# Expert stage of an audio transformer: the two GpSimd multiplies replaced by VectorE reads of PSUM and a second Relu on ScalarE

**Profile.** One profiled execution on the slowest core, in us unless ns is written; L12 is line 12 of the kernel. 1 busy time (PEld: TensorE's weight loads), 2 busy tenths in 40 slices (PEclk: granted clock), 3 DMA queues, 4 the chain that ended last, 5 costly groups with the idle time before them and its releaser, 6 DMA issues.

```text
span 679.1 us, 8644 instructions; the slowest of 8 cores (672.8 to 679.1 us)
## 1 busy us (share of the span) xinstructions
PE 507.2 (75%) x2784; PEld 296.6 (44%) x2784; DVE 494.5 (73%) x1031; ACT 357.4 (53%) x764; POOL 382.7 (56%) x381
## 2 busy tenths in 40 slices
PE   0447326268534389997798999886998997999994
PEld 0213103134212145664455656554565664666664
DVE  4432999788989998999987989999798527531211
ACT  0136565545553676675547686653753444444441
POOL 3050464822343827659655687775767755666662
PEclk9999999999999999997959999986999899999998
DMA  4610621110030000000000000000000000000000
GB/s 105 108 56 0 187 93 47 47 46 1 5 114 9 0 2 0 1 2 1 0 1 2 13 5 1 2 1 0 1 9 10 1 1 0 2 17 3 0 1 17
DMA packets 8984, 15.47 MB, mean 23 GB/s; under 512 B 2378, under 2 KB 6346, under 8 KB 8810
## 3 DMA queue, kind: packets, MB, share of 16 engines
q1 hardware_dynamic: 8940, 14.93, 8.4%
HBM read 13.75 MB, written 1.18 MB: 22 GB/s over the span
## 4 chain that ended last, share of the span: by engine, by line
DVE 43%; PE 32%; ACT 7%; POOL 7%; issue 6%; DMA 2%; SPq 1%; DVEq 0%; POOLq 0%; ACTq 0%
PE bank L571 13%; PE bank L604 9%; DVE ee L1120 7%; DVE q L975 5%; DVE ee L1139 4%; POOL ee L875 3%; DVE pat L975 3%; DVE uring L974 2%; PE bank L588 2%; DVE lring L975 2%; DVE th L975 2%; DVE xq L975 2%; PE bank L516 1%; DVE rmax L1094 1%; DVE pf L974 1%
## 5 line engine op out<-in xcount | busy, mean ns | idle before, releaser
L840 POOL TENSOR_TENSOR uring<-uring,lring 128x384 f32<-128x384 f32 x96 | 116.0, 1208 | 99.6 <-DVE uring L974 97.0
L604 PE MATMUL bank<-w,uring 128*128 128x192 f32 x576 | 123.6, 354 | 0.0
L843 POOL TENSOR_TENSOR uring<-uring,lring 128x384 f32<-128x384 f32 x96 | 115.3, 1202 | 7.5
L571 PE MATMUL bank<-tT,w1h 128*128 128x384 f16 x384 | 98.0, 338 | 9.5 <-ACT lring L755 8.0
L604 PEld LDWEIGHTS bank<-w,uring 128*128 128x128 f32 x576 | 95.6, 197 | 17.1 <-issue 16.4
L571 PE MATMUL bank<-tT,w1l 128*128 128x384 f16 x384 | 97.1, 336 | 0.0
L975 DVE TENSOR_SCALAR lring<-lring 128x384 f32<-128x384 f32 x96 | 39.9, 416 | 74.6 <-ACT lring L755 74.6
L755 ACT ACTIVATE lring<-bank,lift 128x384 f32<-128x384 f32 x96 | 55.9, 582 | 56.9 <-POOL uring L843 28.1
L683 ACT ACTIVATE uring<-bank 128x384 f32<-128x384 f32 x96 | 47.2, 491 | 65.5 <-PE bank L571 65.3
L875 POOL TENSOR_SCALAR ee<-ee,rs 128x187 f32<-128x187 f32 x96 | 47.1, 510 | 46.9 <-DVE rs L1126 46.9
L1120 DVE SCALAR_TENSOR_TENSOR ee<-ee,consts,q 128x187 f32<-128x187 f32 x144 | 71.5, 561 | 0.0
(11 more groups left out here) (197 smaller groups left out, 981.7 us busy)
## 6 DMA issues: line engine op xcount, KB each, us to landing
lring<-in_w SPq DMA_DIRECT2D x4, 768.0 KB, 4.8
uring<-in_w SPq DMA_DIRECT2D x4, 768.0 KB, 5.3
w<-in_w SPq DMA_DIRECT2D x1, 2304.0 KB, 14.6
x<-in_x SPq DMA_DIRECT2D x8, 192.0 KB
ee<-in_wqk SPq DMA_DIRECT2D x1, 960.0 KB, 9.2
out<-res SPq DMA_DIRECT2D x8, 96.0 KB
x<-in_x SPq DMA_DIRECT2D x8, 88.5 KB
ai<-recip SPq DMA_DIRECT2D x1, 480.0 KB, 5.0
```

Source lines behind the costliest of these rows:

```text
L571: last = mm(ps[:, 0:COLS], w[:, col:col + 128], T[:, j, :], start=n == 0, stop=n == 4)
L604: last = mm(o, slot_cols(u[t3 % RING][:, :], s), w2[:, t3, :], start=False, stop=t3 == TILES - 1, skip_group_check=True)
L840: G.tensor_tensor(u[t % RING][:], u[t % RING][:], lin[t % LRING][:], ALU.mult).then_inc(d_half.sem, 1)
L843: G.tensor_tensor(u[t % RING][:], u[t % RING][:], wb[t % LRING][:], ALU.mult).then_inc(d_act.sem, 1)
```

**Old kernel.**

| | before |
|---|---|
| median of 3 runs | 678.17 us (676.89 to 679.4) |
| profiled execution, span of the slowest core | 679.1 us |
| spans of the 8 cores | 672.8 to 679.1 us |
| TensorE busy | 507.2 us (75%) |
| VectorE busy | 494.5 us (73%) |
| ScalarE busy | 357.4 us (53%) |
| GpSimd busy | 382.7 us (56%) |
| chain that ended last | VectorE 43%, TensorE 32%, ScalarE 7%, GpSimd 7%, issue 6% |

**Reference program.**

```python
t = xf * rsqrt(mean(xf * xf) + EPS) * scale
g = t @ gate_w.T + gate_b
vals, idx = top_k(g, 4)                       # full_w: softmax(vals) / K, scattered to [T, 16]
h = einsum('th,ehf->tef', t, w1) + b1
x_glu, x_lin = split(h, 2)
x_glu = minimum(x_glu, 7.0)
x_lin = clip(x_lin, -7.0, 7.0)
h = x_glu * sigmoid(1.702 * x_glu) * (x_lin + 1.0)
y = einsum('tei,eih->teh', h, w2) + b2
out = einsum('teh,te->th', y, full_w) * 4
```

**Modification.** Per tile, GpSimd no longer takes part. VectorE does two scalar_tensor_tensor operations: min(u, GLU_MAX) times the weight, read straight from the PSUM bank B_W, and then (lin - (LIMIT+1)*WSCALE) times that. The linear half is limited by two Relus on ScalarE, the second with scale -1 and bias 2*LIMIT*WSCALE, in the place of the copy of B_W; the minus sign is taken back in the selector matrix. TensorE spreads the weight of the tile one step later (W_LAG = 1), and its next use of B_W waits for VectorE's read instead of ScalarE's copy. The semaphore of the output stores is split in two.

```diff
-TILE_LAG, Y_LAG = 2, 4
+W_LAG, TILE_LAG, Y_LAG = 1, 2, 4
...
+        roof = sb("roof", [128, 1], f32)
...
-        stored = Signal("stored")
+        stored = [Signal(f"stored{i}") for i in range(2)]
...
@@ TensorE
-                    if on_d:
+                    dw, fw = ffn_at(k, t - W_LAG)
+                    if runs(dw):
                         claim_w()
-                        mm(B_W[:, 0:COLS], sel[:, 128 * f:128 * f + 128], wT16[dp], start=True, stop=True
+                        mm(B_W[:, 0:COLS], sel[:, 128 * fw:128 * fw + 128], wT16[dw % 2], start=True, stop=True
                            ).then_inc(d_w_ps.sem, 1)
-                        last_reader[0] = (d_w, d, f)
+                        last_reader[0] = (d_w, dw, fw)
@@ ScalarE
                         S.activation(lin[f % LRING][:], B_L[:, 0:COLS], ACT.Relu, bias=lift[:]).then_inc(d_v.sem, 1)
-                    if runs(d):
-                        sc.wait_ge(*d_w_ps.at(d, f))
-                        S.copy(wb[f % LRING][:], B_W[:, 0:COLS]).then_inc(d_w.sem, 1)
+                        sc.wait_ge(*d_v.at(d, f))
+                        S.activation(lin[f % LRING][:], lin[f % LRING][:], ACT.Relu, scale=-1.0, bias=roof[:]
+                                     ).then_inc(d_cap.sem, 1)
@@ GpSimd
-            def tile(b, t):
-                pool.wait_ge(*d_p.at(b, t))
-                G.tensor_tensor(u[t % RING][:], u[t % RING][:], lin[t % LRING][:], ALU.mult).then_inc(d_half.sem, 1)
-                pool.wait_ge(*d_half.at(b, t))
-                pool.wait_ge(*d_w.at(b, t))
-                G.tensor_tensor(u[t % RING][:], u[t % RING][:], wb[t % LRING][:], ALU.mult).then_inc(d_act.sem, 1)
...
-                    d, f = ffn_at(k, t - TILE_LAG)
-                    if runs(d):
-                        tile(d, f)
@@ VectorE
             def tile(b, t):
-                ve.wait_ge(*d_v.at(b, t))
-                ts(lin[t % LRING][:], lin[t % LRING][:], 2.0 * LIMIT * WSCALE, (1.0 - LIMIT) * WSCALE, ALU.min, ALU.add)
-                ts(u[t % RING][:], u[t % RING][:], GLU_MAX, None, ALU.min).then_inc(d_p.sem, 1)
+                ve.wait_ge(*d_u.at(b, t))
+                ve.wait_ge(*d_w_ps.at(b, t))
+                V.scalar_tensor_tensor(u[t % RING][:], u[t % RING][:], GLU_MAX, B_W[:, 0:COLS], ALU.min, ALU.mult
+                                       ).then_inc(d_w.sem, 1)
+                ve.wait_ge(*d_w.at(b, t))
+                ve.wait_ge(*d_cap.at(b, t))
+                V.scalar_tensor_tensor(u[t % RING][:], lin[t % LRING][:], (LIMIT + 1.0) * WSCALE, u[t % RING][:],
+                                       ALU.subtract, ALU.mult).then_inc(d_act.sem, 1)
...
-                    sel[part + e, 3 * pair + j, 64 * half:64 * half + 64] = 1.0 / WSCALE
+                    sel[part + e, 3 * pair + j, 64 * half:64 * half + 64] = -1.0 / WSCALE
```

More of the change, by code:

```diff
@@ L191, in build @@
         lin = [lring[:, COLS * i:COLS * i + COLS] for i in range(LRING)]
-        wb = [lring[:, COLS * i:COLS * i + COLS] for i in range(LRING, 2 * LRING)]
         stage = [v[:, 0:2 * CHUNK].rearrange("p (t f) -> p t f", t=2) for v in (uring, lring)]
@@ L289, in build @@
         d_w = Signal("d_w", TILES)
-        d_p = Signal("d_p", TILES)
-        d_half = Signal("d_half", TILES)
+        d_cap = Signal("d_cap", TILES)
         d_act = Signal("d_act", TILES)
@@ L394, in store @@
                 for i in range(2):
-                    sp.dma_start(a["out"][b * 2 + i, 0:128, :], res[b % 2][:, i, :]).then_inc(stored.sem, 16)
+                    sp.dma_start(a["out"][b * 2 + i, 0:128, :], res[b % 2][:, i, :]).then_inc(stored[b % 2].sem, 16)
                     sp.dma_start(a["out"][b * 2 + i, 128:TOK, :], res[b % 2][REST_ROWS[i][0]:REST_ROWS[i][1], 2, :]
-                                 ).then_inc(stored.sem, 16)
+                                 ).then_inc(stored[b % 2].sem, 16)
             def load_chunk(c):
@@ L445, in _ @@
             bodies(sp, body)
-            sp.wait_ge(stored.sem, 64 * BLOCKS)
+            for i in range(2):
+                sp.wait_ge(stored[i].sem, 64 * (BLOCKS // 2))
         def misc_jobs(k, t):
@@ L922, in body @@
                         if k - 1 >= 2:
-                            pool.wait_ge(stored.sem, (k - 2) * 64)
+                            pool.wait_ge(stored[(k - 1) % 2].sem, (k - 1) // 2 * 64)
                         G.tensor_tensor(res[(par + 1) % 2][:], h2[:], cn[:], ALU.add).then_inc(c_res.sem, 1)
@@ L955, in _ @@
             V.memset(hmagic[:], HMAGIC)
+            V.memset(roof[:], 2.0 * LIMIT * WSCALE)
             step(V.memset(lift[:], (LIMIT - 1.0) * WSCALE))
```

**Effect.** New time over old: 1.0103, so slower.

The changed kernel takes 685.0 us (median of 4 runs, 684.29 to 685.83) against 677.8 us of the kernel before: a ratio of 1.0103, 95% interval 1.0082 to 1.0125. It is 1% slower; 669 us was forecast. The profiled execution's slowest core spans 683.2 us.

A forecast was written before the change was run, and what follows sets the result against it. VectorE was taken to bound the kernel while tiles run beside the attention (to about 560 us), TensorE alone after 600 us. Relief -27, tile +6 and tie +12 sum to -9 us: 669 us, range 648 to 693.

The forecast's parts named there:

- VectorE was stretched by GpSimd: Tiles beside the attention: GpSimd's multiplies stretch VectorE's own instructions; their removal saves 22 us in 250, or 27 in 310.
- GpSimd's two multiplies lie off the path: Tiles beside the attention: the two GpSimd multiplies are not on the path, only stretch VectorE's instructions; no separate size given.
- the tile costs about 0.55 us per operation on VectorE: 57 tiles beside the attention: two new VectorE operations, 1.1 us together against 1.0 us before, +6 us.
- the relief turns into time one for one: Up to about 560 us: VectorE sets the pace, busy 49 of 50 us, so its 27 us relief counts in full.
- the tie takes 10 to 12 us, half of the rest: B_W freed by VectorE in its own order, so TensorE and small products wait: 10 to 12 us lost, an estimate.
- The strongest way to the other side: Tie 5 us dearer per block, or GpSimd's remaining scaling holding VectorE: near 690 us; slower by over 0.5% 0.28.
- the last stretch, bound by TensorE alone, gains nothing: After 600 us: TensorE alone bounds, busy 50 of 50 us, so the change gives nothing there.

**Why the prediction was wrong.**

**The main cause.** The changed kernel is slower, 685.0 us against 677.8, because TensorE must wait for VectorE before it may use PSUM bank B_W again. This tie between the two engines costs 21.8 us. The change did two things of opposite sign. It took GpSimd's multiplies away, which speeds up VectorE, and it made the reading of PSUM bank B_W VectorE's job, so that TensorE's next use of that bank waits for VectorE's program order. The second outweighs the first. Four kernels form a square, all medians in us:

| | bank freed without VectorE | bank freed by VectorE's tile |
|---|---|---|
| GpSimd multiplies | 678.8 (the kernel before) | 716.7 |
| no GpSimd multiplies | 663.2 | 685.0 (the changed kernel) |

Without the tie, the rest of the change is worth 15.6 us; the tie, added to that, costs 21.8 us. Sum +6.2 us; in the first comparison, with 677.8 us for the kernel before, it was +7.2 us. The two effects don't simply add up: with GpSimd's multiplies still there, the tie costs 37.9 us. The square isn't perfectly clean: the kernel at the lower left multiplies by a constant tile instead of the weight, and in the one at the upper right ScalarE's copy stands one step later and VectorE's tile waits for it. But the changed kernel with ScalarE's copy of the bank put back, and the weight matmul back in the tile's own step, took 665.1 us in a complete computation. The later weight matmul isn't the cause of the loss: the kernel at the lower left keeps it.

**Where the 21.8 us lie.** TensorE waited 24.3 us for VectorE's tile in the changed kernel, and not at all where it no longer had to wait for that read (the kernel at the lower left, here called untied). Against this, its waits for VectorE's splits of the attention and expert inputs were 15.2 us shorter (18.5 + 8.5 against 20.7 + 21.5 us; first the changed kernel, then the untied one):

```profile
PE bank L504 <- DVE split L1046: 18.5, 2, 10.6
PE bank L504 <- DVE split L1183: 8.5, 1, 8.5
```

```profile
PE bank L505 <- DVE split L1184: 21.5, 4, 8.5
PE bank L505 <- DVE split L1047: 20.7, 2, 12.8
```

With all smaller waits, TensorE was idle 7.9 us longer (170.5 against 162.6). The same 2784 matmuls were also busy 13.3 us longer, 512.7 us against 499.4. Together that is the 21.2 us between the two spans (683.2 and 662.0). The longer busy time goes with a lower granted clock, 0.960 on the mean against 0.975. In the changed kernel the clock fell after such waits: after one of 2.34 us from 1.00 to 0.86 and then to 0.50 (1.2 of 2.4 GHz) for 2 us. The untied kernel has fewer such falls, after waits of 3.9 to 4.7 us for the splits. That the clock accounts for all of the 13.3 us was not measured apart. The Trainium skill, "TensorE: Matmul & The Clock Gate", section "What's actually happening", says that the gate sets TensorE's clock by how busy the engine has lately been; the trace agrees, with 0.50 granted right after the pause of 2.34 us.

**Step by step.**

- *That VectorE was stretched by GpSimd.* Right, and larger than forecast; the size was an estimate for the smaller operations. The prediction took off 22 us of VectorE's time in 250 us and added about 5 for the tile. Measured, VectorE's busy time went from 229.3 to 193.4 us, tile included: 36 us less where 17 were forecast. With two multiplies per tile put back on scratch data, for which nothing waits, the changed kernel lost 23 us (708.1). One of the single instructions that the prediction took as undisturbed was not: the key rounding of 0.37 us ran while GpSimd scaled the softmax, and its mean in the changed kernel is 0.26 us.
- *That GpSimd's two multiplies lie off the path.* Not quite. In the kernel before, ScalarE waited 28.1 us for the second multiply, which frees the buffer of the linear half, and TensorE waited 8.0 us for ScalarE's Relu of that half:

```profile
ACT lring L755 <- POOL uring L843: 28.1, 14, 4.9
PE bank L571 <- ACT lring L755: 8.0, 5, 2.8
```

  The changed kernel and the untied one have no such waits. How much of the 15.6 us comes from this, and how much from VectorE's relief, no run tells apart.
- *That the tile costs about 0.55 us per operation on VectorE, 1.1 us where it was 1.0.* Right: 0.54 and 0.58 us, against 0.58 and 0.42 before. Half of the old operations on the gate half took 354 ns or less, so much of their mean of 584 ns came from a minority of stretched ones. The count was a little low: 64 tiles start before 560 us in the kernel before, not 57, which is worth under 1 us.
- *That the relief turns into time one for one.* Wrong. The prediction counted 27 - 6 = 21 us over the stretch; without the tie it was 15.6 us, with a larger relief. It took VectorE as setting the pace from one window, 400 to 450 us, where VectorE was busy 49 of 50 us and TensorE 44. Over the 310 us that it priced, TensorE was the busier of the two, 282.3 us against 266.5 (columns: window, length, then PE, PEld, DVE, ACT, POOL):

```profile
250.00:560.00 310.00, 282.30 (x1649) 171.49 (x1648) 266.53 (x531) 187.37 (x409) 212.50 (x198) 0.94 0.01 3
```

  So VectorE's relief soon ran into TensorE: even without the tie, VectorE waited 110.0 us for the weight matmul.
- *That the tie takes 10 to 12 us, half of the rest.* This is the step that failed most. It named the right mechanism, but the size was a guess worked out from no row, and it was 21.8 us. The guess named the small products that queue for the same bank but gave them no price of their own: they are 16.6 of the 24.3 us of waiting. It had no term for TensorE's longer busy time at a lower clock, 13.3 us. With the 5.4 us that the relief fell short of 21, these 9.8 us over 12 account for 15.2 of the 16.2 us between the forecast, 9 us faster, and the result, 7.2 us slower.
- *The strongest way to the other side.* The prediction had it: TensorE nearly as loaded as VectorE, and the tie dearer by 5 us per block, which would give 690 us. In kind that is what happened, with a smaller size: the tie was 9.8 us dearer over the four blocks, and the kernel ended at 685. A slower kernel had a chance of 0.28.
- *That the last stretch, bound by TensorE alone, gains nothing.* Right: from 600 to 650 us TensorE is busy 50.0 of 50 us in both kernels, with 280 and 281 matmuls.

**A reading to be careful with.** In the changed kernel VectorE's largest wait by far is the one for the weight matmul, 134.4 us. It looks like the damage, but most of it is slack: with the tie gone and the kernel 22 us faster, 110.0 us of it were still there. The damage showed in six short lines of TensorE's waits, 24.3 us in all.

**What to carry to other kernels.**

When the reader of a shared PSUM bank changes, ask who frees the bank, and in whose program order: an engine with steps of 7 us between its reads holds up everything that needs the bank, even if its operation is cheap and its total load falls. A 0.46 us copy on an engine with room, which frees the bank within the step, was worth 20 us here. When two engines are both busy about 90% of a stretch, price a new wait between them from their step lengths and by every job that uses the bank, and price relief of the one only up to the other. Read which of two engines sets the pace over the whole stretch, not in one window of it.

**What the runs showed of the hardware.**

GpSimd's work slows VectorE even if nothing waits for it, and not every instruction alike. With GpSimd's two multiplies per tile put back into the changed kernel on scratch data, VectorE's tile operation with one operand in PSUM took 541 ns on average, as without them (544), while the one with both operands in SBUF rose from 580 to 614. The extremes, as min/median/max in ns, from the same kernel, 250 to 500 us:

```profile
L1247 DVE SCALAR_TENSOR_TENSOR uring<-uring,bank x43: 494/547/556, 251.0 to 496.3; 128x384 f32<-128x384 f32 x43
```

```profile
L1251 DVE SCALAR_TENSOR_TENSOR uring<-lring,uring x43: 557/557/1232, 251.6 to 496.9; 128x384 f32<-128x384 f32 x43
```

The first never exceeded 556 ns, the second reached 1232. In the changed kernel itself, where GpSimd still does its other work (43 us in these 250), the first form's longest is 556 ns as well and the second's 1178. So it is the means, 580 and 614, that show what the multiplies add:

```profile
L1242 DVE SCALAR_TENSOR_TENSOR uring<-lring,uring x46: 557/558/1178, 252.6 to 497.6; 128x384 f32<-128x384 f32 x46
```

The Trainium skill, "SBUF — State Buffer", section "Who interferes with whom", says that a VectorE instruction with two SBUF inputs contends with GpSimd's reads, and one with at most one SBUF input, outside certain fast modes, does not. These rows agree.

A pause of TensorE of 2.34 us cost twice: once as the pause, and again as 2 us at a granted clock of 0.50 (1.2 GHz) behind it. Not every such pause did: after one of 2.05 us at 496 us the changed kernel kept 1.00 from 500 to 550 us. The kernel before kept 1.00 around the first of these times, but it has falls of its own elsewhere: over the span its mean granted clock is 0.966, that of the changed kernel 0.960.
